# A graph-attention layer on one core: accumulator cleared by other engines, beta added tile by tile, exponentials and iota row in PSUM, id scaling on ScalarE

## The edit

- The half of `acc` that held the normalised nodes is set to zero by ScalarE (a scaled copy of a column of ones, scale 0) after its last reader; Pool clears the other half, and the columns past the last tile, at the start of the program. VectorE's `memset` is gone.
- Beta is added to `x_sb` one node tile per edge group, in group s for tile s, instead of in one instruction.
- The iota row (20 columns) and the three buffers of exponentials lie in `ps_d`, a PSUM bank that the node phase uses for transposes; VectorE copies the iota row there after the node phase.
- The two scalings of the destination ids (`dst_s`, `bnd_s`) move from VectorE to ScalarE. A pass for a wide window waits for the next group's exponentials first.

```diff
--- before.py
+++ after.py
@@ -81,7 +81,6 @@
         ones = sb("ones", [P, P])
         diag = sb("diag", [P, GT])
         iota_i = sb("iota_i", [P, WIN], I32)
-        iota_f = sb("iota_f", [P, WIN])
         proj_sb = sb("proj_sb", [P, D + 2 * ED])
         wout_sb = sb("wout_sb", [P, D])
         rhs_set = sb("rhs_set", [P, ROW])
@@ -121,7 +120,6 @@
         dst_rel = sb("dst_rel", [P, RING, GT])
         logit = sb("logit", [P, H, GT])
         centred = sb("centred", [P, H, GT])
-        ex = sb("ex", [P, RING, H, GT])
         one_hot = sb("one_hot", [P, RING, GT, WIN], BF16)
         sx = sb("sx", [P, 4, QT, H, WIN])
         sx_sum = sb("sx_sum", [P, 2, 2, H, WIN])
@@ -143,6 +141,8 @@
         e_t = ps_b[:, 0:P]
         max_back = ps_b[:, P:2 * P]
         bounds_max = ps_b[:, 2 * P:2 * P + NB]
+        iota_f = ps_d[:, RING * P:RING * P + WIN]
+        ex = ps_d[:, 0:RING * P].rearrange("p (r h t) -> p r h t", r=RING, h=H)
 
 
         w_loaded = sem("w_loaded")
@@ -350,6 +350,9 @@
             nc.gpsimd.affine_select(out=hb, in_=hb, compare_op=ALU.is_ge, fill=0.0, base=HD - 1,
                                     pattern=[[HD, H], [0, HD]], channel_multiplier=-1).then_inc(consts_done, 1)
 
+            nc.gpsimd.memset(acc[:, 1, :], 0.0).then_inc(acc_zero, 1)
+            nc.gpsimd.memset(acc[:, 0, NT * P:NPAD], 0.0).then_inc(acc_zero, 1)
+
             def keep(g, k):
 
                 pool.wait_ge(ht_done, g + 1)
@@ -442,6 +445,18 @@
             node_groups(act, bring_back)
             act.wait_ge(o_pre, NG)
             act.dma_start(o_dram, o_sb).then_inc(o_out, 16)
+            act.wait_ge(ht_again, NG)
+            nc.scalar.activation(h_t[:, 0:NT * P], ones[:, 0:1].to_broadcast([P, NT * P]), ACT.Copy,
+                                 scale=0.0).then_inc(acc_zero, 1)
+
+            def scale_ids(s, r, it):
+
+                iv = ints_sb[:, r, :]
+                act.wait_ge(ints_ready[r], it * 16 + 16)
+                if not isinstance(s, int) or s > 0:
+                    act.wait_ge(masked, s * 6)
+                nc.scalar.activation(dst_s[:, :], iv[:, DST_ROWS], ACT.Copy, scale=1e30).then_inc(scaled, 1)
+                nc.scalar.activation(bnd_s[:, :], iv[:, BOUNDS], ACT.Copy, scale=1e30).then_inc(scaled, 1)
 
             def exps(s, r, windows):
 
@@ -453,10 +468,12 @@
                 act.wait_ge(centred_done, s + 1)
                 nc.scalar.activation(ex[:, r, :, :], centred[:, :, :], ACT.Exp).then_inc(ex_done, 1)
 
+            scale_ids(0, 0, 0)
             exps(0, 0, Q)
 
             def group(it, r, windows, after, after2):
                 if after:
+                    scale_ids(it * RING + r + 1, (r + 1) % RING, it + (r + 1) // RING)
                     exps(it * RING + r + 1, (r + 1) % RING, after)
 
             rounds(act, group)
@@ -663,12 +680,11 @@
 
                 dve.wait_ge(consts_done, 7)
                 dve.wait_ge(w_loaded, 16 * 8)
-                v.tensor_copy(iota_f[:, :], iota_i[:, :]).then_inc(set_step, 1)
+                v.tensor_reduce(diag[:, :], ident[:, :].rearrange("p (h k) -> p k h", h=H), AX_X, ALU.add).then_inc(set_step, 1)
                 v.tensor_copy(rhs_set[:, 0:D], ident[:, :]).then_inc(set_ready, 1)
                 v.tensor_scalar(rhs_set[:, D:ROW], head_block[:, :].rearrange("p (h d) -> p h d", h=H)[:, :, 0],
                                 a_col[:, 0:1], None, ALU.mult).then_inc(set_ready, 1)
                 v.tensor_scalar(b_rep[:, :], ones[:, :], b_col[:, 0:1], None, ALU.mult).then_inc(set_ready, 1)
-                v.tensor_reduce(diag[:, :], ident[:, :].rearrange("p (h k) -> p k h", h=H), AX_X, ALU.add).then_inc(set_step, 1)
                 dve.wait_ge(set_mm, 4)
                 v.tensor_copy(w_node[:, :], ps_a[:, 0, 0, 0:ROW]).then_inc(weights_done, 1)
                 v.tensor_copy(w_edge[:, :], ps_a[:, 0, 1, 0:ROW]).then_inc(weights_done, 1)
@@ -725,10 +741,8 @@
             dve.wait_ge(table_out, 16 * NG)
             node_groups(dve, pre_output)
             dve.wait_ge(ht_again, NG)
-            v.memset(acc[:, :, :], 0.0).then_inc(acc_zero, 1)
-            v.tensor_tensor(x_sb[:, :, :], x_sb[:, :, :], be_row[:, :].unsqueeze(1).to_broadcast([P, NT, D]),
-                            ALU.add).then_inc(x_beta, 1)
-            dve.wait_ge(acc_zero, 1)
+            v.tensor_copy(iota_f, iota_i[:, :]).then_inc(set_step, 1)
+            dve.wait_ge(acc_zero, 3)
             dve.wait_ge(set_step, 2)
 
             def add_rows(n, q, r, it):
@@ -746,7 +760,7 @@
             at = dve.alloc_register("extra_node")
 
             def make_hot(r, done):
-                v.tensor_tensor(one_hot[:, r, :, :], iota_f[:, :].unsqueeze(1).to_broadcast([P, GT, WIN]),
+                v.tensor_tensor(one_hot[:, r, :, :], iota_f.unsqueeze(1).to_broadcast([P, GT, WIN]),
                                 dst_rel[:, r, :].unsqueeze(2).to_broadcast([P, GT, WIN]), ALU.is_equal).then_inc(done, 1)
 
             def make_sx(r, q, k, done):
@@ -790,8 +804,6 @@
                 iv = ints_sb[:, r, :]
                 dve.wait_ge(ints_ready[r], it * 16 + 16)
 
-                v.tensor_scalar(dst_s[:, :], iv[:, DST_ROWS], 1e30, None, ALU.mult).then_inc(scaled, 1)
-                v.tensor_scalar(bnd_s[:, :], iv[:, BOUNDS], 1e30, None, ALU.mult).then_inc(scaled, 1)
                 tile_bounds = iv[:, BOUNDS][:, 0:2 * GT].rearrange("p (q c) -> p q c", q=Q)
                 v.tensor_tensor(spans[0:1, :], tile_bounds[0:1, :, 2 * QT - 1], tile_bounds[0:1, :, 0],
                                 ALU.subtract).then_inc(spans_done, 1)
@@ -884,6 +896,9 @@
                     spread_ex(s, r, q, after, r1, it1)
                     if q == 2 and after:
                         prepare(s + 1, it1, r1, after)
+                    if q == 2 and not (isinstance(s, int) and s >= NT):
+                        xs = tile(x_sb, s)
+                        v.tensor_tensor(xs, xs, be_row[:, :], ALU.add).then_inc(x_beta, 1)
                     if q % 2:
                         add_windows(s, r, q - 3, q - 1)
                 if after:
@@ -898,6 +913,8 @@
                 with dve.If(width >= WIN):
                     with dve.Fori(WIN, width + 1, WIN) as off:
                         done = dve.snap(passes, min_val=0, max_val=NS * NPAD)
+                        if after:
+                            dve.wait_ge(ex_done, s + 2)
                         dve.wait_ge(in_acc, s * Q + (Q - 2 if after else windows) + 4)
                         v.tensor_scalar(dst_rel[:, r, :], dst_rel[:, r, :], -float(WIN), None, ALU.add).then_inc(x_rel, 1)
                         dve.wait_ge(x_rel, done + 1)
@@ -926,7 +943,7 @@
             dve.wait_ge(den_safe, 1)
             v.reciprocal(recip, recip).then_inc(recip_done, 1)
             dve.wait_ge(o_again, 16)
-            dve.wait_ge(x_beta, 1)
+            dve.wait_ge(x_beta, NT)
 
             def final_part(g, k):
                 if there(g):
```

## What the kernel has to compute

```python
h = relu(layernorm(x))
x_proj = (concat([h[src], edge_attr]) @ W_proj.T + b_proj).reshape(-1, 4, 32)
e = sum(x_proj * attn_vec, axis=-1)              # one logit per edge and head
ex = exp(e - segment_max(e, dst)[dst])
alpha = ex / segment_sum(ex, dst)[dst]
h_neigh = segment_sum(x_proj * alpha, dst)
o = relu((h_neigh + h) @ W_out.T + b_out)
out = x + layernorm(o) * gamma + beta
```

## The kernel as it stood

| what | value |
|---|---|
| time, median of 3 runs | 2229.26 us (2227.74 to 2233.42) |
| span of the profiled execution | 2225.2 us |
| Pool (GpSimd) busy | 1613.9 us, 73% |
| of it the gathers, L370, x1612 | 1566.2 us, mean 972 ns |
| idle time of Pool right before the gathers | 496.8 us, all "issue" |
| TensorE matmuls busy | 1540.4 us, 69% |
| VectorE busy | 1399.4 us, 63% |
| ScalarE busy | 118.8 us, 5% |
| chain that ended last | Pool 69%, issue 24%, VectorE 2%, TensorE 2%, the rest under 4% |

### Its profile

How to read it: one execution, slowest core, us unless ns; L and a number is a source line. 1 busy time by engine, 2 the same in 40 slices (tenths; PEclk the granted TensorE clock), 3 DMA queues, 4 the chain that set the end, 5 groups by cost and what they waited for, 6 DMA issues and landing times.

```text
span 2225.2 us, 29643 instructions
## 1 busy us (share of the span) xinstructions
PE 1540.4 (69%) x7457; PEld 1283.0 (58%) x7457; DVE 1399.4 (63%) x4613; ACT 118.8 (5%) x321; POOL 1613.9 (73%) x1670
## 2 busy tenths in 40 slices
PE   4357767767677676677776776767777767677663
PEld 3346655656566565556665655656555656566553
DVE  5546666666566566666666666656656666566566
ACT  5100000000000000000000000000000000000005
POOL 1777777777777777777777777777777777777725
PEclk9655555555555555555555555555555555555557
DMA  4423323223233232232332323323323223233222
GB/s 119 155 54 79 94 76 96 76 75 97 75 82 91 76 96 74 76 96 76 79 93 75 97 74 77 96 75 88 84 76 96 75 75 97 75 85 87 76 67 58
DMA packets 83343, 187.36 MB, mean 84 GB/s; under 512 B 28470, under 2 KB 49288, under 8 KB 76392
## 3 DMA queue, kind: packets, MB, share of 16 engines
q0 software_dynamic: 51584, 109.05, 21.3%
q1 hardware_dynamic: 29384, 70.75, 9.2%
q10 hardware_dynamic: 2208, 6.10, 0.8%
HBM read 175.95 MB, written 9.72 MB: 83 GB/s over the span
## 4 chain that ended last, share of the span: by engine, by line
POOL 69%; issue 24%; DVE 2%; PE 2%; ACT 1%; ACTq 1%; DVEq 0%; DMA 0%; POOLq 0%; SPq 0%
POOL rows L370 69%; ACT h_ring L430 1%; DVE stats L682 0%; PE ps_c L608 0%; DVE sx L754 0%; ACTq L412 0%; PE ps_a L631 0%; DVE acc L769 0%; DVE sx_sum L760 0%; PE ps_d L510 0%; DVE mv L685 0%; POOL acc L396 0%; PE ps_b L510 0%; DVE acc L942 0%; PE ps_a L502 0%
## 5 line engine op out<-in xcount | busy, mean ns | idle before, releaser
L370 POOL DMA_INDIRECT rows<-table,ints_sb x1612 | 1566.2, 972 | 496.8 <-issue 496.8
L608 PE MATMUL ps_c<-sx,rows 128*128 128x80 f32 x3224 | 802.2, 431 | 264.3 <-DVE sx_sum L760 264.3
L608 PEld LDWEIGHTS ps_c<-sx,rows 128*128 128x128 f32 x3224 | 717.3, 328 | 374.4 <-DVE sx_sum L760 295.9
L739 DVE TENSOR_TENSOR rows<-rows,ps_a 128x528 f32<-128x528 f32 x403 | 282.6, 701 | 407.1 <-DMA rows<-table,ints_sb 403.7
L537 PE MATMUL ps_a<-w_edge,ee_sb 64*128 64x132 f32 x3224 | 502.8, 464 | 37.3 <-DVE rows L739 36.3
L537 PEld LDWEIGHTS ps_a<-w_edge,ee_sb 64*128 64x128 f32 x3224 | 380.1, 321 | 126.1 <-issue 52.5
L769 DVE TENSOR_TENSOR acc<-acc,ps_c 32x40 f32 x1612 | 310.2, 192 | 127.1 <-DVE acc L769 71.5
L760 DVE TENSOR_REDUCE sx_sum<-sx 128x80 f32<-128x320 f32 x403 | 279.0, 692 | 13.9
L754 DVE TENSOR_TENSOR sx<-one_hot,ex 128x320 f32<-128x320 bf16 x403 | 198.1, 491 | 98.3 <-issue 62.7
L550 PE MATMUL ps_b<-ident,logit 128*128 128x128 f32 x51 | 24.2, 475 | 237.8 <-ACT logit L449 237.8
L614 PE MATMUL ps_c<-sx_sum,ones 128*128 128x160 f32 x404 | 165.7, 514 | 0.0
(11 more groups left out here) (96 smaller groups left out, 633.1 us busy)
## 6 DMA issues: line engine op xcount, KB each, us to landing
ee_sb<-ee_in SPq DMA_DIRECT2D x51, 1024.0 KB, 5.4
rows<-table,ints_sb POOLq DMA_INDIRECT x1612, 2.5
ints_sb<-ints_in SPq DMA_DIRECT2D x51, 128.5 KB, 2.1
table<-rows SPq DMA_DIRECT2D x12, 264.0 KB, 2.7
o_dram<-rows ACTq DMA_DIRECT2D x1, 3136.0 KB, 9.6
rows<-o_dram SPq DMA_DIRECT2D x1, 3136.0 KB, 11.5
out<-x_sb SPq DMA_DIRECT2D x12, 256.0 KB
x_sb<-x_in SPq DMA_DIRECT2D x1, 512.0 KB, 4.8
```

Of the source, the lines that this page charges most:

```text
L370: pool.indirect_dma_start(out=rows[:, r, j, :], out_offset=None, in_=table, in_offset=bass.IndirectOffsetOnAxis(ap=ints_sb[:, r, SRC_COLS. ...
L608: nc.tensor.matmul(ps_c[:, bank, first:first + H * WIN], rows[:, r, q * QT + j, 0:D], sx[:, k, j, :, :].rearrange("p h n -> p (h n)"), sta ...
L739: v.tensor_tensor(g, g, ps_a[:, q % 2, :, 0:2 * ROW], ALU.add).then_inc(added, 1)
```

## Expected

The prediction took GpSimd's gather issue to bound the kernel where the change acts. From 2229.3 us it took 20.1 for the seam and 13 for the steady stretch, giving 2196 us, range 2187 to 2211.

## Timing with the edit

New time over old: 0.9831, so faster.

| | before | after |
|---|---|---|
| time, median | 2230.4 us (2227.7 to 2233.4, 4 runs) | 2195.7 us (2187.1 to 2196.5, 4 runs) |
| span of the profiled execution | 2225.2 us | 2193.0 us |
| gathers, x1612 | 1566.2 us | 1531.8 us |
| idle time right before them | 496.8 us | 498.0 us |

The ratio is 0.9831, 95% interval 0.9809 to 0.9854: the kernel is faster by about 1.7%.

The account below looks back on a forecast made before the run.

Parts of the forecast that it names:

- GpSimd sets the pace: Where the change acts: gather issue on GpSimd bounds the time, each gather about 0.94 us plus 0.30 us issue.
- Of the seam, 20.1 us were counted: Between node phase and first edge group: clearing and beta addition leave VectorE's path, the 21.08 us gather returns 20.1 us.
- the steady stretch: The 1553 gathers of the edge groups, 20 to 28 us above 0.94 to 0.945 each: 13 us returned.
- the two scalings of the destination ids: Steady groups on VectorE: counted with one-hot and sx as most of what overlaps the lengthened gathers; no separate size.
- the 49 short additions of beta: Edge groups on VectorE: they join, each perhaps 0.27 us and seldom met by a gather.
- operands in PSUM might double the time of sx and one_hot: Steady groups: VectorE rather than Pool then paces them, time near 2245 us; slower was given chance 0.03.
- The start was taken as unchanged: Head of the program: Pool zeroes in idle time there; the sum has no term for the start.
- the tail stays: Behind the last gather: the tail stays, with no term in the sum.

## Review

### Why the prediction was right, and where its reasons were not

The main cause: GpSimd issues 1612 gathers one after the other, and that chain sets the time. A VectorE instruction with both inputs in SBUF lengthens a gather that begins under it: the gather, 0.94 us when undisturbed, ended 0.81 to 0.83 us after the instruction did. The change takes such instructions out of the gathers' way: the beta addition at the seam (the stretch between the node phase and the first edge group), `one_hot`, which compares the iota row with the ids, and `sx`, which multiplies one_hot by the exponentials. What gathers took above 0.945 us fell from 45.1 to 7.2 us; the gathers together went from 1566.2 to 1531.8 us and the span from 2225.2 to 2193.0 us.

That both inputs count was shown by two kernels that differ in one operand: with beta added to all 6272 columns by one VectorE instruction at the seam, a gather took 7.07 us under an instruction of 6.68 us; with the beta row in PSUM the instruction took 6.69 us and the gathers under it 0.94 us. The Trainium skill, page "SBUF — State Buffer", section "Who interferes with whom", has a VectorE instruction with two SBUF inputs contend with a GpSimd instruction that reads SBUF, and one with at most one SBUF input, outside VectorE's two-port modes, not. These two kernels agree with both halves, with 7.07 against 0.94 us.

Point by point:

- That GpSimd sets the pace was right before and after: 69% of the chain that ended last is gathers and 24% issue, most of it theirs (idle time right before the gathers is 496.8 of 2225.2 us before, 498.0 of 2193.0 us after).
- Of the seam, 20.1 us were counted, and a gather of 21.08 us became gathers of 0.94 us. The size was read off the row, and the reason given for it was wrong in part. It named VectorE's clearing of the accumulator beside the addition of beta, because all operands of both lie in SBUF. With the clearing alone put back on VectorE every gather under it took 0.94 us (2192.5 us in all). With the addition alone put back, in one instruction, one gather lost 6.1 us (2200.0 us in all). The other 14.0 us came from the addition standing right behind the clearing: in the kernel before, one added wait between the two took the time from 2227.6 to 2214.2 us, and the addition placed first gave 2213.2 us beside the same 2227.6. So moving the clearing to ScalarE and Pool returned something only because the addition was behind it. Spreading beta tile by tile removes both parts of the loss.
- For the steady stretch 13 us were counted. The gathers there went from 0.9581 to 0.9500 us each, which over 1553 gathers is 12.6 us. The part due to holding was larger: sx had held gathers for 10.2 us and one_hot for 9.5 us, both gone, against about 2 us more under other instructions; 3.5 us were given back by slightly longer gathers throughout the execution that was profiled. With exponentials and iota row put back in SBUF the kernel took 2219.6 us, 23.9 us more than the changed one, so the move to PSUM carries this part. The 23.9 us are not the share of this part in the gain: one_hot met 39 gathers in that run, where it had met 18 in the kernel before.
- That the two scalings of the destination ids were among those that lengthen gathers was wrong: they held two gathers, for 0.03 us, in the whole trace before. Their move to ScalarE explains nothing of the gain by itself; whether it shifted which gathers meet the other instructions was not isolated.
- That the 49 short additions of beta are seldom met was right: in the trace after, none of the 65 lengthened gathers came free at the end of one.
- That operands in PSUM might double the time of sx and one_hot, the way to a slower kernel that was feared, did not come about: one_hot took 825 ns before and after, sx 491 and 484 ns.
- The start was taken as unchanged, and the first gather began at 62.3 us before and 64.9 us after, 2.7 us lost. In the six other profiles it began at 65.0 to 68.7 us, also in kernels with the old start. The cause of this spread was not isolated, and it can't be put down to the change.
- That the tail stays was right: from the end of the last gather to the end of the program it was 105.8 us before and 105.1 us after.

The predicted 2196 us thus met 2195.7 us with a seam of the right size for a reason that was half right, and a steady part whose net size agreed. That it came within 1 us is luck in part: the larger return from holding, the 3.5 us of longer gathers and the later start were not in the sum, and they happened to cancel nearly.

### What to carry to other kernels

Where GpSimd issues gathers without pause, look on VectorE for instructions with two SBUF inputs, and move one input to PSUM; in this kernel that cost VectorE nothing (one_hot took 825 ns either way), and moving them back cost 23.9 us. Don't move work off VectorE for its length alone: a clearing of 13312 columns with no such addition right behind it held no gather. And see what stands behind a long instruction: one wait between the clearing and the addition behind it was worth 13.4 us here.

### What the runs showed of the hardware

An instruction with two SBUF inputs held a gather before it ran. In the kernel before, a gather that began at 72.47 us lasted until 93.55 us, 0.81 us after the addition's end, though the addition's own 6.63 us began at 86.11 us; until then VectorE was on the clearing, which held nothing wherever no such addition waited right behind it. The two kernels with the wait and with the other order show it; by which means the engine does it is not shown. The recorded start of the clearing (75.04 us) is not the moment to count from: VectorE shows 2.7 us idle ahead of it in the kernel before and in all three experiments with a clearing on VectorE, and the held gather began within that gap.

This is not so for every pair. In the trace of the kernel before, 38 gathers began under a row addition (one input in PSUM) with sx, both inputs in SBUF, right behind it and no wait between; they took 0.94 to 0.95 us, though sx ended 0.52 us or more after they began. One of them:

```profile
1002.04 0.71 DVE L739 TENSOR_TENSOR rows<-rows,ps_a 128x528 f32<-128x528 f32 x1
...
1002.40 0.94 POOL L370 DMA_INDIRECT rows<-table,ints_sb  x1 [0.30 <-issue]
1002.66 0.48 DVE L754 TENSOR_TENSOR sx<-one_hot,ex 128x320 f32<-128x320 bf16 x1
```

Why the addition behind the clearing held and sx behind the row addition did not is not shown.

Where gather and instruction began almost together, the instruction gave way. In the trace before, nine gathers that began within 0.03 us of the start of sx took 0.94 to 0.95 us, and sx took 0.53 to 0.55 us there, where its mean is 0.49.

Two whole tiles as inputs are not the only form that holds. The mask instructions `not_first` and `not_last` read one SBUF tile and, as a scalar, one column of it. In the trace after, all three gathers that began under the one with 0.2 us or more to come, and all seven under the other, took over 0.955 us, at most 1.17. No mask was moved to PSUM, so what holds there was not isolated.

The Trainium skill, page "SBUF — State Buffer", section "Who interferes with whom", infers that a `tensor_tensor` takes only the shared read interface while descriptor generation needs the write interface; the indirect gathers of this kernel were held by one nevertheless, for 6.1 us under the addition by itself.
